# Value bias as a matmul, key steps one iteration later, and a reordered bridge between an expert loop and attention

**Trace summary.** How to read it: one execution, slowest core, us unless ns; L and a number is a source line. 1 busy time by engine, 2 the same in 40 slices (tenths; PEclk the granted TensorE clock), 3 DMA queues, 4 the chain that set the end, 5 groups by cost and what they waited for, 6 DMA issues and landing times. The chain is left out here.

```text
span 389.7 us, 6208 instructions; the slowest of 8 cores (378.5 to 389.7 us)
## 1 busy us (share of the span) xinstructions
PE 317.1 (81%) x2219; PEld 221.8 (57%) x2219; DVE 299.3 (77%) x540; ACT 213.9 (55%) x339; POOL 196.6 (50%) x250
## 2 busy tenths in 40 slices
PE   0688789899999987899996674886988887868775
PEld 0356577677777766677784341154655665653322
DVE  1849576999669685888999538986899998865882
ACT  2564344555655442464655112289699997960751
POOL 3575995366555342465663000288567675624210
PEclk9999898999999998999999888599799998998969
DMA  7979603135555522243300375949889795100001
GB/s 167 329 229 324 197 0 110 44 87 157 171 176 177 176 69 67 67 133 111 103 34 0 96 240 153 275 168 261 334 230 322 222 306 223 55 2 0 0 1 54
DMA packets 17326, 57.18 MB, mean 147 GB/s; under 512 B 2320, under 2 KB 3088, under 8 KB 14224
## 3 DMA queue, kind: packets, MB, share of 16 engines
q1 hardware_dynamic: 17008, 56.27, 47.0%
q10 hardware_dynamic: 288, 0.52, 0.5%
HBM read 56.14 MB, written 0.66 MB: 146 GB/s over the span
## 5 line engine op out<-in xcount | busy, mean ns | idle before, releaser
L1234 DVE CUSTOM_DVE_ANT_0 d_scores<-d_ps,key_scales_bcast 128x1024 f32<-128x1024 f32 x64 | 76.1, 1218 | 9.2 <-DMA key_scales_bcast<-s_skT 5.8
L300 POOL TENSOR_TENSOR f_ffn_low<-f_ffn,f_w_high 128x512 fp32r<-128x512 f32 x32 | 48.4, 1512 | 61.0 <-ACT f_w_high L472 61.0
L1205 ACT ACTIVATE d_steps<-d_scores,d_bias,query_scales 128x2048 uint16<-128x2048 f32 x32 | 67.2, 2101 | 11.0 <-POOL d_bias L1185 11.0
L1287 PE MATMUL d_ps<-key_stepsT,query_stepsT 128*128 128x512 bf16 x128 | 45.0, 441 | 12.7 <-DVE d_max L1234 10.1
L1307 PE MATMUL d_pp<-identb,d_steps 128*128 128x128 bf16 x512 | 37.1, 225 | 8.2 <-DVE d_stepsT L1258 5.8
L1307 PEld LDWEIGHTS d_pp<-identb,d_steps 128*128 128x128 bf16 x512 | 30.8, 101 | 10.7 <-DVE d_stepsT L1258 7.2
L599 ACT ACTIVATE f_gelu<-f_ph,f_bias 128x256 f32<-128x256 f32 x16 | 7.6, 473 | 44.3 <-PE f_ph L960 44.3
L1184 POOL TENSOR_SCALAR d_minus_largest<-d_max,d_minus_sq 128x1 f32<-128x1 f32 x32 | 11.9, 372 | 38.1 <-DVE d_max L1234 37.4
L1317 PEld LDWEIGHTS d_po<-value_steps,d_stepsT 128*128 128x128 f16 x512 | 21.2, 98 | 16.1 <-DVE d_stepsT L1258 3.7
L300 POOL TENSOR_TENSOR f_ctx_split<-ctxT,f_ctx_split 128x512 fp32r<-128x512 f32 x16 | 22.7, 1421 | 11.7 <-ACT f_ctx_split L472 11.3
L300 POOL TENSOR_TENSOR f_ctx_split_v<-ctxT,f_ctx_split_v 128x512 fp32r<-128x512 f32 x16 | 22.5, 1409 | 8.2 <-ACT f_ctx_split_v L472 8.1
(11 more groups left out here) (269 smaller groups left out, 815.4 us busy)
## 6 DMA issues: line engine op xcount, KB each, us to landing
key_scales_bcast<-s_skT SPq DMA_DIRECT2D x16, 1024.0 KB, 11.2
f_ffn<-in_ffn SPq DMA_DIRECT2D x16, 640.0 KB, 5.6
values_and_weights<-in_w1T SPq DMA_DIRECT2D x8, 512.0 KB, 6.2
values_and_weights<-in_w2T SPq DMA_DIRECT2D x8, 512.0 KB, 7.6
d_w<-in_w1T SPq DMA_DIRECT2D x4, 1024.0 KB, 10.9
d_w<-in_w2T SPq DMA_DIRECT2D x4, 1024.0 KB, 9.4
ctxT<-in_ctxT SPq DMA_DIRECT2D x3, 1024.0 KB, 14.3
ctxT<-in_ctxT SPq DMA_DIRECT2D x4, 256.0 KB, 7.4
```

The costliest lines, as they stand in the source:

```text
L300: return eng.tensor_tensor(out.bitcast(F32R), x, y, ALU.subtract)
L1205: act.activation(PI[:, j, :], S[:, j, :], ACT.Exp, bias=nb[:, w, j:j + 1], scale=c["sq"][:, w % QT, HG * (w // QT) + j:HG * (w // QT) + j ...
L1234: dve.tensor_tensor_reduce(S[:, j, h * HALF:(h + 1) * HALF], PS[:, u % 2, :], SK[:, head % RING, h * HALF:(h + 1) * HALF], 1.0, -3.0e38, A ...
L1287: last = pe.matmul(PS[:, h, q * 512:(q + 1) * 512], Q[:, w % QT, w // QT, j, :], K[:, w // QT, at:at + 512], start=True, stop=True)
```

**Timings so far.**

| | before |
|---|---|
| median of 3 runs | 393.85 us (392.24 to 394.0) |
| the profiled execution's own time / its span | 391.82 us / 389.7 us |
| spans of the 8 cores | 378.5 to 389.7 us |
| busy, share of the span: TensorE, VectorE, ScalarE, GpSimd | 81%, 77%, 55%, 50% |
| TensorE busy of 10 us, in 120 to 130, 140 to 150, 150 to 160 us | 10.00, 6.32, 8.65 us |
| granted TensorE clock in the same three stretches | 1.00, 0.92, 0.91 |
| broadcast of one head's key scales (1,024 KB), issue to landing, median | 11.2 us |

**Computes.**

```python
x = x + _L0_xattn_ref(_layernorm(x), ctx_2048)      # fp8 block-quantised product
x = x + _L0_ffn_ref(_layernorm(x), Wr, br, W1, b1, W2, b2, A1, B1, A2, B2)   # top 2 of 8 LoRA experts
x = x + _L1_xattn_ref(_layernorm(x), ctx_2048, Wq, bq, Wkv, bkv, Wp, bp)
x = x + _L1_ffn_ref(_layernorm(x), w1, g1, w2, g2)  # ternary weights
# inside _L1_xattn_ref
kv = (cond @ Wkv + bkv).reshape(1, -1, 2, H, hd)
k, v = kv[:, :, 0], kv[:, :, 1]
q = _fq_sym(q, axis=-1); k = _fq_sym(k, axis=-1)    # a scale for each token and head
v = _fq_sym(v, axis=2)                              # a scale for each channel, over all tokens
```

**Patch.** The value bias is split into a high and a low row (rows 0 and 32 of a 64-row tile of zeros) and added in PSUM by a matmul with ones, the last of each value product; the additions on GpSimd and VectorE go, and ScalarE copies all 16 value tiles. Ten value tiles come before the loop. Key tile f is multiplied in iteration f, rounded and transposed in iteration f + 1, and the last one in the bridge. On VectorE the maxima of five tiles move ahead of the loop, the other maxima, the value scales and the weight scales ahead of the mixture of an iteration. The bridge has another order on TensorE, ScalarE and VectorE. In the front, the third value tile is interleaved with the small fp8 product.

```diff
-    EARLY = 9
+    EARLY = 10
-    MEANS_AT = 7
-    LARGEST_AT = 8
-    SPREAD_AT = 9
-    MAXIMA_AT = {0: (0, 4), 1: (4, 3), 2: (7, 2), 5: (9, 4), 7: (13, 3)}
+    LARGEST_AT = 7
+    SPREAD_AT = 8
+    MEANS_AT = 10
+    MAXIMA_AT = {0: (5, 2), 1: (7, 3), 4: (10, 3), 5: (13, 2), 6: (15, 1)}
+    MAXIMA_OF = [(0, 3), (3, 2)] + [MAXIMA_AT[f] for f in sorted(MAXIMA_AT)]
...
# GpSimd
-                def v_bias(t):
-                    pool.wait_ge(bv_in, 16)
-                    pool.wait_ge(va_s, t + 1)
-                    pool.tensor_tensor(v_raw(t)[:, 0, :], v_raw(t)[:, 0, :], BV, ALU.add).then_inc(vb_s, 1)
...
# ScalarE, in the loop
-                    if f >= 1:
-                        k_copied(f - 1)
+                    if f >= 2:
+                        k_copied(f - 2)
...
+                    if loop_tile(f) is not None:
+                        act.wait_ge(cl_s, f + 1)
+                        v_copied(loop_tile(f))
...
# ScalarE, bridge
-                k_copied(TT - 1)
+                k_copied(TT - 2)
+                for j in range(QT):
+                    act.wait_ge(z2p_s, j + 1)
+                    act.copy(ZQ[:, :, j * P:(j + 1) * P], blocks(PH[:, j, :], P)).then_inc(zq_s, 1)
                 act.wait_ge(*of_pe("key_scales_transposed"))
                 act.copy(SKT[:, :, :], blocks(KTR[:, 0:2 * P], P)).then_inc(of_act_s, 1)
-                for j in range(QT):
-                    act.wait_ge(z2p_s, j + 1)
-                    act.copy(ZQ[:, :, j * P:(j + 1) * P], blocks(PH[:, j, :], P)).then_inc(zq_s, 1)
+                k_copied(TT - 1)
...
# VectorE, ahead of the loop
                 dve.wait_ge(y_s, QT * KB)
+                v_largest(*MAXIMA_OF[0])
...
                 dve.tensor_tensor(lg[:, :, :], lg[:, :, :], bcast(mxl, E), ALU.subtract).then_inc(sh_s, 1)
+                v_largest(*MAXIMA_OF[1])
...
# VectorE, the loop
+                for f in range(FB):
+                    if f >= 1:
+                        k_steps(f - 1)
+                    if f in MAXIMA_AT:
+                        v_largest(*MAXIMA_AT[f])
                     if f == LARGEST_AT:
                         v_scales()
+                    if f == MEANS_AT:
+                        weight_scales()
+                    mixed(f)
+                    if f == 1:
+                        bias2_added()
+                    mix_low(f)
                     for t, n in ROUND_AT.get(f, ()):
                         v_rounded(t, n)
...
                 normalise(3 * QT - 1)
+                k_steps(TT - 1)
...
# TensorE
+                def v_bias(t):
...
+                    pe.matmul(kp(("v", t)), ONES[:, :].bitcast(F32R), BVS[:, :].bitcast(F32R), start=False, stop=True).then_inc(pv_s, 1)
...
                     if loop_tile(f) is not None:
                         v_product(loop_tile(f))
-                    if f + 1 < TT:
-                        k_product(f + 1)
+                    k_product(f)
                     pe.wait_ge(g_s, f * 2 + 1)
                     adapter(f, 1)
                     if f >= 1:
                         down(f - 1)
-                    k_transpose(f)
+                        k_transpose(f - 1)
+                down(FB - 1)
...
+                pe.wait_ge(z_s, 2 * QT + 1)
+                z_transpose(PH[:, 0, :], 0, z2p_s)
+                q_product(0)
+                pe.wait_ge(z_s, 2 * QT + 2)
+                z_transpose(PH[:, 1, :], 1, z2p_s)
                 pe.wait_ge(sk_s, 1)
                 turn(("s", 0))
                 for n in range(2):
                     last = pe.transpose(KTR[:, n * P:(n + 1) * P], SKA[:, n * (H // 2):(n + 1) * (H // 2), :].rearrange("p h t -> p (h t)"), c["ident"][:, :])
                 last.then_inc(of_pe_s, 1)
-                down(FB - 1)
...
+                q_product(1)
+                k_transpose(TT - 1)
```

More of the change, by code:

```diff
@@ L124, in build_front @@
     RA = 2
-    EARLY = 9
+    EARLY = 10
     ROWED = 7
+    IN_V = EARLY - ROWED
+    BIAS_ROWS = 64
     EARLY_ABS = 2
     LOOP_ABS = 2
-    MEANS_AT = 7
-    LARGEST_AT = 8
-    SPREAD_AT = 9
-    MAXIMA_AT = {0: (0, 4), 1: (4, 3), 2: (7, 2), 5: (9, 4), 7: (13, 3)}
-    ROUND_AT = {9: ((7, 2), (0, 2)), 10: ((2, 2),), 11: ((4, 2), (6, 1)), 12: ((9, 2),), 13: ((11, 2), (13, 2)), 14: ((15, 1),)}
-    MAXIMA = 2 * len(MAXIMA_AT) - 1
+    LARGEST_AT = 7
[3 more added lines that the diff above has]
+    MAXIMA_OF = [(0, 3), (3, 2)] + [MAXIMA_AT[f] for f in sorted(MAXIMA_AT)]
+    MAXIMA = 2 * len(MAXIMA_OF) - 1
+    ROUND_AT = {8: ((0, 2), (2, 1)), 9: ((3, 2),), 10: ((5, 2),), 11: ((7, 2),), 12: ((9, 1), (10, 2)), 13: ((12, 2),), 14: ((14, 2),)}
     CHUNKS_OF_V = [x for f in sorted(ROUND_AT) for x in ROUND_AT[f]]
@@ L142, in build_front @@
         WA = parts.take(RA, F // 2)
-        BV = parts.take(D)
+        BVS, ONES = c["value_bias"][0:BIAS_ROWS, :], m.sb("f_ones_rounded", [BIAS_ROWS, P])
         WV, WVL, WVH, ZQ = c["wv"], c["wv_low"], c["wv_high"], c["zq"]
@@ L149, in build_front @@
         parts = Parts(qz.bitcast(F32))
+        parts.take(2 * D)
         VM, RVB = parts.take(D), parts.take(D)
@@ L152, in build_front @@
         BQ = m.sb("f_bq", [P, D])
+        BV = BQ[0:BIAS_ROWS, :]
         BIAS2 = m.sb("f_bias2", [P, D])
@@ L235, in build_front @@
             "variance", "rstd", "xq_ready", "xq_transposed", "xqT_ready", "cross_block", "cross_added"))
-        pv_s, va_s, vb_s, vd_s, vr_s, vi_s = (S("v_" + k) for k in (
-            "product", "copied_by_scalar", "bias_added", "added_by_vector", "rounded", "steps"))
+        pv_s, va_s, vr_s, vi_s, bvh_s, bvl_s = (S("v_" + k) for k in (
+            "product", "copied", "rounded", "steps", "bias_high", "bias_low"))
         wvh_s, wvl_s, chv_s, clv_s, vm_s, vmr_s = (S("v_" + k) for k in (
@@ L269, in build_front @@
         loop_tile = lambda f: EARLY + f if EARLY + f < TT else None
-        KP_USES = [("v", i) for i in range(EARLY)] + [("k", 0)]
+        KP_USES = [("v", i) for i in range(EARLY)]
         TURNS = []
@@ L274, in build_front @@
                 KP_USES.append(("v", loop_tile(f)))
-            if f + 1 < TT:
-                KP_USES.append(("k", f + 1))
+            KP_USES.append(("k", f))
             if f == MEANS_AT:
@@ L282, in build_front @@
                 TURNS.append(("r", 0))
-            TURNS.append(("k", f))
-        TURNS.append(("s", 0))
+            if f >= 1:
+                TURNS.append(("k", f - 1))
+        TURNS += [("s", 0), ("k", TT - 1)]
         kp = lambda use: KP[:, KP_USES.index(use) % 2, :]
         def v_raw(t, n=1):
-            if t < ROWED:
-                return VRA[:, t:t + n, :]
+            if t < IN_V:
+                at = TT + 2 * (t - IN_V)
+                return blocks(c["v"][:, at:at + 2 * n, :].rearrange("p a n -> p (a n)").bitcast(F32), D)
             if t < EARLY:
-                at = TT + 2 * (t - EARLY)
-                return blocks(c["v"][:, at:at + 2 * n, :].rearrange("p a n -> p (a n)").bitcast(F32), D)
+                return VRA[:, t - IN_V:t - IN_V + n, :]
             return CTX[:, t - EARLY:t - EARLY + n, :, :].rearrange("p t k n -> p t (k n)")
@@ L347, in _ @@
                 sp.dma_start(B2[:, :], a["B2c"]).then_inc(q_in, 16)
+                sp.wait_ge(bvl_s, 1)
                 sp.dma_start(BQ[:, :], row(a["bq"], D)).then_inc(q_in, 16)
@@ L436, in _ @@
                 low_ctx_v(6)
+                low_w1(0)
+                low_ctx_v(7)
                 for k in range(1, KB):
                     low_wk(k)
-                low_w1(0)
-                low_ctx_v(7)
-                low_ctx(0)
                 low_w1(1)
                 low_ctx_v(8)
-                low_ctx(1)
+                low_ctx(0)
+                low_ctx_v(9)
                 low_w2(0)
-                for t in range(3, 6):
-                    v_bias(t)
                 pool.wait_ge(g2_in, 16)
@@ L453, in _ @@
                 for f in range(FB):
[L454 to L457, removed]
+                    if f + 1 < TT:
+                        low_ctx(f + 1)
                     if f + 1 < TT - EARLY:
@@ L524, in _ @@
                     act.dma_start(X[:, j, :], a["x"][j * P:(j + 1) * P, :]).then_inc(x_in[j], 16)
+                act.wait_ge(con_s, 1)
+                for at in (0, 32):
+                    act.dma_start(BV[at:at + 1, :], a["bv"].rearrange("(o n) -> o n", o=1)).then_inc(bv_in, 16)
+                act.wait_ge(bv_in, 32)
+                high(BVS[:, :], BV).then_inc(bvh_s, 1)
+                act.wait_ge(con_s, 2)
+                high(ONES[:, :], c["ones"][0:BIAS_ROWS, :]).then_inc(bvh_s, 1)
                 high_ctx_v(0)
@@ L542, in _ @@
                     act.copy(XQT[:, :, j * P:(j + 1) * P], blocks((KTR, PT2)[j][:, :], P), saturate=False).then_inc(xqt_s, 1)
+                high_ctx_v(3)
                 v_copied(2)
@@ L555, in _ @@
                 high_ctx_v(6)
-                for k in range(2, KB):
-                    high(WKS[:, 1, k, :], WKR[:, k, :]).then_inc(wkh_s, 1)
```

(156 more changed lines are left out.)

38 lines of the change are left out of this document (6 added, 32 removed).

**Outcome.** Run time went down by 0.7%.

The kernel took 390.06 us (median of 20 executions, 387.96 to 395.74) against 393.4 us for the kernel before (20 executions): a ratio of 0.993, 95% interval 0.9908 to 0.9952, so 2.75 us or 0.7% less (the medians themselves lie 3.34 us apart).

The account below looks back on a forecast made before the run. TensorE was taken as the limit between about 60 and 210 us. From 393.85 us, 9 gained on waits, 2.5 lost to bias matmuls and 2.5 to late key scales gave 389.85, stated as 389.8, range 385.5 to 395.0 us.

Parts of the forecast that it names:

- The waits of the loop and the bridge: TensorE's waits for key steps, maxima, weight scales and ScalarE's key-scale copy, plus lower clock: about 9 us gained.
- a lower clock around the longest wait: In the loop: granted clock falls to 0.91 to 0.92 around TensorE's longest wait, estimated at 1.5 us.
- 1.4 us were forecast: Bridge behind the loop: key scales wait another 1.41 us for ScalarE's copy, counted among the waits to be removed.
- The bias matmuls: Value products on TensorE: 16 matmuls at 0.23 us, 3.7 us; part of the front's ten fills idle time, so 2.5.
- The front: Ahead of the loop: ten bias matmuls partly fall into TensorE's idle time; the tenth value tile brings no change.
- The late key scales: Bridge: broadcasts start near 234 us on the old clock, not 219.09; later heads and weights arrive late, costing 2.5 us.
- The strongest rival: Follow-up experiments' theory, absent from the prediction: GpSimd's queue order alone costs the lead; no chance given.
- The way to the other side: First attention tiles held up 9 us or more while VectorE fills loop gaps: 397 us; slower by over 0.5%: 0.16.

**Why the prediction was right in its total and wrong in most of its terms.**

**What moved the time.** The change brought the start of attention 9.8 us forward and lost most of that lead at the second softmax step, because the broadcasts of the key scales and the weights queued behind them start later. The number that shows it: with the last key tile's steps and scales alone put back ahead of the normalisation, the first score came 2.2 us later, yet the weights were used 7.4 us earlier, the last softmax step came 7.2 us earlier and the clean executions took 381.44 to 385.52 us (0.9817 of the time before, 0.9728 to 0.9906), against 390.06 us (0.993) for the change as it is. In each of the four kernels in which GpSimd rounds a quarter of the weights behind every softmax bias the third attention tile follows the first use of the weights by 24 us on the mean of the cores (24.5 before, 23.9 after, 24.0 with early scales, 24.0 with the bias in 128 rows), whenever the first score came. So the third tile goes with the start of the weights' use there, and not with the score.

**The total.** Forecast were 389.85 us as a sum and 389.8 as the time, in a range of 385.5 to 395.0; measured were 390.06 us. The direction and the total were right, but that the sum came within 0.3 us is luck: its terms were wrong by more than the result and cancelled.

**The waits of the loop and the bridge (9 us to be gained: right in kind, gained in other places).** TensorE's three waits at the key transposes, 7.8 us on core 0, fell to 1.0. But the loop became shorter by 1.9 us only (146.00 to 144.15 us, means of eight cores), since six bias matmuls in it cost 0.62 us each and a new wait of 2.1 us stands ahead of the value maxima. The 1.5 us that the forecast put down to a lower clock around the longest wait were not gained in the loop: core 0's granted clock was 0.92 and 0.91 from 140 to 160 us before, and after it fell to 0.85 from 140 to 150 us, behind the new wait. The bridge, from the last adapter matmul to the first score, shrank by 4.1 us (32.3 to 28.3) where 1.4 us were forecast; with the last key tile's steps and scales put back it took 30.6 us, so 2.3 us of the gain are shown to come from moving them, and the rest was not tested by itself.

**The bias matmuls (2.5 us of cost): mis-sized.** They were priced at 0.23 us like their 128-row neighbours; a 64-row matmul among 128-row ones cost 0.62 us, so 16 come to 9.9 us and not 3.7. With the rows filled up to 128 by zeros it was 0.23 us, an iteration with a value tile went from 10.97 to 10.59 us, and the first score came 5.0 us earlier. The Trainium skill, "TensorEngine Tiling (Array Packing)", section Key Properties, says that a change of the tiling mode, not just of the tile, drains TensorE; the trace agrees in that each such matmul cost 0.39 us more than the padded one, though a drain as such is no row of it.

**The front: missed.** The prediction gave it nothing but a share of the bias. The stretch up to the loop became 3.9 us shorter in spite of the long bias matmuls. On core 0 TensorE's waits for VectorE's normalised rows, router mask and residual (2.8, 1.5 and 0.9 us) shrank to 0.2; between 20 and 60 us it was busy for 39.35 us instead of 33.27, and from 40 to 50 us the granted clock was 1.00 instead of 0.83, so part of that stretch no longer ran at the lower level (1.2 of 2.4 GHz) to which it had fallen behind those gaps. That the third value tile, now around the small fp8 product, and the tenth, ahead of the loop, are what fills the gaps fits the timeline, but no run took them out. GpSimd's additions went at the same time; none of the waits on core 0 before was for GpSimd, so they are the less likely cause.

**The late key scales (2.5 us of cost): the mechanism was right, the size was not.** The forecast put the first broadcast near 234 us on the time line of before and named the weights behind it; it came at 225.26 us on a time line that led by 9.8, so near 235. On the mean of the cores the lead of 9.8 us was 0.4 us at the second softmax step: 9.4 us given back there, 9.3 us missing at the last softmax step, and 7.1 by the times (9.8 less 2.75). What was not worked out is how long the weights stand in the queue, and the order of GpSimd. Five broadcasts of 1,024 KB, the first issued only 6.5 us ahead of the first weights where it had been 22, kept these 19.4 us from issue to use instead of 9.5, and GpSimd takes them up before it makes the second softmax bias; ScalarE waited 14.94 us. The Trainium skill, "TensorE: Matmul & The Clock Gate", opening table, has the queues of ScalarE, VectorE and GpSimd as strictly first in, first out; the trace agrees, with the second bias at 253.99 us right behind the first weights at 252.50.

**The strongest rival, GpSimd's order alone, fell.** With the first tile's four biases ahead of its weights the second softmax step came 12.6 us earlier, yet the third tile only 3.1 and the last softmax step 1.9 us (means of eight cores); the wait came back as 7.07 us on core 1 ahead of the second tile, and the third tile again followed the first use of the weights, now by 20.6 us. The same edit in the kernel before gained nothing (one execution of 393.97 us against 391.47 to 392.8). The order decides where the late weights are felt. Its worth in time in the changed kernel is not settled: on one chip it took 390.22 and 390.32 us against 391.47 to 392.8 for the kernel before, on another 385.57 us, once, against 389.33 to 392.94.

**The way to the other side** that was named (late broadcasts and weights cost 9 us or more, and VectorE fills the loop's gaps, 397 us) came half true: 9.4 us were given back, but TensorE's waits for VectorE in the loop did fall, to 1.0 us, and the front and the bridge brought gains that were not forecast.

**What to carry to other kernels.**

When a producer is moved later to clear a busy engine, follow its output through the queue it shares: what is priced is the arrival of the last thing that stands behind it, here weights for another engine, and not of the thing itself. Where an engine on the critical path has a step in its queue whose data can be late, moving that step back may only move the wait: here the second softmax step came 12.6 us earlier by it and the last one 1.9 us. A lead at one landmark is worth something only if it is still there at the last one. A small matmul among large ones is to be priced by its shape in the timeline, and can be cheaper when padded with zeros to its neighbours' row count.

**What the runs showed of the hardware that was not expected.**

A fp32r matmul of 64 rows and 512 columns between 128-row ones took 0.62 us of TensorE's time, the same padded to 128 rows 0.23 us, at a granted clock of 1.00. A transfer of 1,024 KB took 7.6 us from issue to use where the first of the five broadcasts ahead of it in SyncE's queue was issued 19.3 us before it, and 19.4 us where that was 6.5 us. And with TensorE's gaps in the front filled, the granted clock from 40 to 50 us rose from 0.83 to 1.00.
